# A gated recurrent layer with an expert layer on eight cores: loads packed, modulation folded into the input weights, the own half moved between the wz and wh products

## The chip, the cores and the metric

One Trainium2 chip, all eight cores. Each core runs the same program on its own 512 output tokens (half a sequence of 1024) and its own pair of experts. Nothing is exchanged between cores. The time is that of the slowest core, in microseconds of the device.

## What is computed

The reference, cut to what matters (4 sequences of 1024 tokens, 128 features, 512 expanded; 8 experts):

```python
mod = silu(c) @ wmod                      # six rows of 128 per sequence: sa, ca, ga, sb, cb, gb
h = layernorm(x) * (1 + ca) + sa
x_in, x_skip = silu(h @ W1 + b1), silu(h @ W2 + b2)
z, h_tilde = sigmoid(x_in @ Wz + bz), x_in @ Wh + bh
hs = scan over tokens of (1 - z) * hs + z * h_tilde
x = x + ga * ((x_skip + hs) @ Wo + bo)
h = layernorm(x) * (1 + cb) + sb
xa = layernorm(h, ln_g, ln_b) @ attn_w + attn_b + h
y = gelu(xa @ w1[e] + b1[e]) @ w2[e] + b2[e]      # expert e by position
x = x + gb * gelu(y @ next_w + next_b)
```

## The kernel before

All values lie feature by token, 128 features on the partitions. A core holds 1024 tokens of its sequence in eight tiles of 128: the **front half** (512 tokens ahead of its own, needed only to bring the scan's state up to the core's own tokens; zero for a core with a sequence's first half) and the **own half**. Matmuls run in fp16 with the weights and the moving values split in a high and a low part; a product is three matmuls, high by high, low by high, high by low (`product`, L919, L920, L923). Weights are scaled by WSCALE = 64 in their split.

Each engine follows a list written out by hand, and waits on semaphores. The order on TensorE (its list is at the end of the block of `tensor`) is: eight filler matmuls on zeros, the modulation columns (shift1, scale1; L1148), three fillers, four transposes of the normalised front half (L933), four fillers, the front half through w1 in twelve matmuls (`input_planes_high`, `input_planes_low`: L947, L951, L956), the modulation rows and the attention bias (L1154, L1155, L1162), the transposes of the own half, the own half through w1, the own half through w2 (`skip_planes`), the front half through wz (`gate_front`, 48 matmuls of 512 columns), through wh (`hidden_front`, 48), and then the own half through wz and wh in parts of 256, 128 and 128 tokens (`gate_plane`, `hidden_plane`), mixed with the output products. The last part, from attention to the experts, is a chain in which TensorE, ScalarE, VectorE and GpSimd take turns.

`modulated` (ScalarE, L406) writes the transposed normalised half twice, times scale1 plus shift1, once as fp16 (xm_hi) and once as fp32 (xm), each from PSUM; `modulated_low` (VectorE, L597) makes the low part from the two. `front_split` (VectorE, L601, L603) does the same for the front's xin. `split_hi` on GpSimd (L305) makes the high parts of wz and wh, ScalarE (L400) those of the others; `split_lo` (VectorE, L551) the low parts. `own_low` (GpSimd, L318) makes the low part of the own half's xin. `driven` and `scanned` (VectorE, L613, L631) form z times the hidden value and scan. The loads are issued by SP, apart from two by ScalarE (the second pair of x tiles and the modulation weights of shift1 and scale1), so that 15 tensors come in 21 transfers.

## Time and profile before

| | us |
|---|---|
| median of 2 runs | 87.02 (86.87 to 87.17) |
| the profiled execution's own time | 87.24 |
| its span on the slowest core (core 2) | 85.7 |
| spans of the eight cores | 82.6 to 85.7 |

| engine, core 2 | busy us | share of the span | instructions |
|---|---|---|---|
| PE | 75.6 | 88% | 612 |
| DVE | 67.5 | 79% | 188 |
| ACT | 45.9 | 53% | 107 |
| POOL | 32.9 | 38% | 53 |

PE is TensorE, DVE VectorE, ACT ScalarE, POOL GpSimd; SPq and ACTq are the sequencers that issue transfers. A row of a timeline gives the start in us from the span's first instruction, the busy time of the group, the engine, the line of the kernel, the operation, the tile written and those read, the shape, how many instructions it holds, and in brackets the idle time ahead of it with what ended it. Matmuls are pipelined, so a group's last one is counted some 0.16 us beyond the instant at which the next can issue. An fp32 matmul counts twice, since it runs in two passes. DMA loads end at about 21 us of the span.

### The profile page before, as it was taken

The numbers are of one execution on the slowest core, as the hardware profiler recorded it, in microseconds if no ns is written. First come the engines' busy times: TensorE is split into PE (matmuls) and PEld (weight loads), VectorE is DVE, ScalarE is ACT, GpSimd is POOL, SyncE is SP. The second block draws the span as 40 slices with busy tenths as digits, with TensorE's granted clock in tenths as the row PEclk, the third lists the DMA queues.
The fourth block names the chain that finished last, engine by engine and source line by source line (L and its number), as shares of the span: only waits on it lengthen the run. The fifth ranks groups of instructions, "written<-read, shape, count | busy, mean of one in ns | idle before, by whom it ended". The sixth has DMA issues, their size and how long they took to land.

```text
span 85.7 us, 2151 instructions; the slowest of 8 cores (82.6 to 85.7 us)
## 1 busy us (share of the span) xinstructions
PE 75.6 (88%) x612; PEld 49.8 (58%) x612; DVE 67.5 (79%) x188; ACT 45.9 (53%) x107; POOL 32.9 (38%) x53
## 2 busy tenths in 40 slices
PE   1999977486999999999999999999999947999950
PEld 0354414333444454444458888999999924788830
DVE  2086667799999978999999208997999999699950
ACT  0602625574999951995003650376277732579840
POOL 4036098993008990000000000336237655656500
PEclk9999999999999999999999999999999996599998
DMA  0998999993000000000000000000000000000012
GB/s 0 215 164 201 345 346 343 311 341 131 8 4 0 0 0 0 0 0 0 0 8 0 0 0 0 4 8 4 0 0 8 0 0 4 0 0 8 4 61 61
DMA packets 3467, 5.52 MB, mean 64 GB/s; under 512 B 512, under 2 KB 1792, under 8 KB 3456
## 3 DMA queue, kind: packets, MB, share of 16 engines
q1 hardware_dynamic: 3024, 5.06, 20.0%
q10 hardware_dynamic: 432, 0.33, 1.1%
q8 instruction: 5, 0.08, 0.3%
q14 instruction: 6, 0.05, 0.2%
HBM read 5.13 MB, written 0.26 MB: 63 GB/s over the span
## 4 chain that ended last, share of the span: by engine, by line
PE 60%; DVE 13%; issue 10%; DMA 8%; ACT 2%; SPq 1%; POOL 1%; DVEq 0%; ACTq 0%
PE bank L923 14%; PE bank L920 14%; PE bank L919 14%; DMA x_all<-x 8%; PE bank L956 2%; PE bank L1104 2%; DVE xm_lo L597 2%; DVE hs L631 2%; DVE bb L613 2%; PE bank L1086 2%; DVE stats L559 2%; PE bank L1109 1%; POOL rstd L312 1%; PE bank L1094 1%; PE bank L1087 1%
## 5 line engine op out<-in xcount | busy, mean ns | idle before, releaser
L324 POOL TENSOR_TENSOR s_lo<-wh_raw,s_hi 128x128 f16<-128x128 f32 (+1 forms) x10 | 6.1, 606 | 27.7 <-ACT s_hi L447 27.7
L919 PE MATMUL bank<-xin_hi,wh_hi 128*128 128x128 f16 (+2 forms) x64 | 15.9, 272 | 0.0
L920 PE MATMUL bank<-xin_hi,wh_lo 128*128 128x128 f16 (+2 forms) x64 | 15.9, 272 | 0.0
L923 PE MATMUL bank<-xin_lo,wh_hi 128*128 128x128 f16 (+2 forms) x64 | 15.9, 272 | 0.0
L919 PE MATMUL bank<-xin_hi,wz_hi 128*128 128x128 f16 (+2 forms) x64 | 15.9, 272 | 0.0
L920 PE MATMUL bank<-xin_hi,wz_lo 128*128 128x128 f16 (+2 forms) x64 | 15.9, 272 | 0.0
L923 PE MATMUL bank<-xin_lo,wz_hi 128*128 128x128 f16 (+2 forms) x64 | 15.9, 272 | 0.0
L434 ACT ACTIVATE z<-bank,cols_sb 128x128 f32<-128x128 f32 (+2 forms) x16 | 7.6, 474 | 9.1 <-PE bank L923 8.5
L312 POOL TENSOR_TENSOR rstd<-var_eps,minus_half 128x2 f32<-128x2 f32 (+1 forms) x10 | 7.2, 720 | 10.4 <-DVE var_eps L570 10.4
L613 DVE SCALAR_TENSOR_TENSOR bb<-bank,bh,z 128x128 f32<-128x128 f32 (+2 forms) x16 | 7.4, 464 | 4.2 <-PE bank L923 4.2
L318 POOL TENSOR_TENSOR xin_lo<-hs,xin_hi 128x512 f16<-128x512 f32 x4 | 6.4, 1623 | 5.9 <-ACT xin_hi L418 5.9
L928 PE MATMUL bank<-zeros 128*128 128x512 f16 x15 | 6.8, 620 | 1.9 <-DVE zeros L771 1.9
L447 ACT ACTIVATE s_hi<-wh_raw 128x128 f16<-128x128 f32 (+1 forms) x12 | 4.0, 345 | 7.9 <-DVE wh_raw L639 7.9
L436 ACT ACTIVATE a<-bank,minus_bz 128x128 f32<-128x128 f32 (+2 forms) x16 | 7.6, 475 | 0.0
L919 PEld LDWEIGHTS bank<-xin_hi,wz_hi 128*128 128x128 f16 x64 | 6.3, 98 | 2.2
L920 PEld LDWEIGHTS bank<-xin_hi,wh_lo 128*128 128x128 f16 x64 | 6.3, 98 | 2.1
L919 PEld LDWEIGHTS bank<-xin_hi,wh_hi 128*128 128x128 f16 x64 | 6.3, 98 | 2.1
L920 PEld LDWEIGHTS bank<-xin_hi,wz_lo 128*128 128x128 f16 x64 | 6.3, 98 | 2.1
L923 PEld LDWEIGHTS bank<-xin_lo,wz_hi 128*128 128x128 f16 x64 | 6.3, 98 | 2.1
L923 PEld LDWEIGHTS bank<-xin_lo,wh_hi 128*128 128x128 f16 x64 | 6.3, 98 | 2.1
L631 DVE TENSOR_TENSOR_SCAN hs<-a,bb 128x512 f32<-128x512 f32 x4 | 4.9, 1225 | 0.7 <-DVE bb L613 0.7
L551 DVE SCALAR_TENSOR_TENSOR wh_lo<-wh_raw,wh_hi 128x512 f16<-128x512 f32 x4 | 5.4, 1404 | 0.0
(155 smaller groups left out, 176.0 us busy)
## 6 DMA issues: line engine op xcount, KB each, us to landing
wz_raw<-wz SPq DMA_DIRECT2D x2, 512.0 KB, 8.9
wh_raw<-wh SPq DMA_DIRECT2D x2, 512.0 KB, 10.7
w_raw<-w SPq DMA_DIRECT2D x2, 256.0 KB, 5.9
up_raw<-up SPq DMA_DIRECT2D x2, 256.0 KB, 9.7
dn_raw<-dn SPq DMA_DIRECT2D x2, 256.0 KB, 9.5
x_all<-x SPq DMA_DIRECT2D x1, 256.0 KB, 6.8
wmod_sb<-wmod SPq DMA_DIRECT2D x1, 256.0 KB, 7.4
wo_raw<-wo SPq DMA_DIRECT2D x1, 256.0 KB, 10.0
```

Source lines behind the costliest of these rows:

```text
L312: nc.gpsimd.tensor_tensor(rstd[n][:, at], var_eps[n][:, at], minus_half[:, 0:len(tiles)], ALU.pow).then_inc(s_rstd[n], 1)
L318: nc.gpsimd.tensor_tensor(xin_lo[:, j, N:], xin_plane(1, j), xin_hi[:, j, N:], ALU.subtract).then_inc(s_xin_lo1, 1)
L324: nc.gpsimd.tensor_tensor(s_lo[:, j, at], s32[:, j, at], s_hi[:, j, at], ALU.subtract).then_inc(s_s_lo[p][j], 1)
L434: nc.scalar.activation(z[:, j, at], gate_bank(grp, j), ACT.Sigmoid, scale=UNSCALE, bias=cols[:, C_BZ + j:C_BZ + j + 1]).then_inc(s_z, 1)
L436: nc.scalar.activation(a[:, j, at], gate_bank(grp, j), ACT.Sigmoid, scale=-UNSCALE, bias=minus_bz[:, j:j + 1]).then_inc(s_a, 1)
L551: nc.vector.scalar_tensor_tensor(out=w_lo[n][:, at], in0=(source or raw[n])[:, at], scalar=WSCALE, in1=w_hi[n][:, at], op0=ALU.mult, op1=A ...
L613: nc.vector.scalar_tensor_tensor(out=bb[:, j, at], in0=hidden_bank(grp, j), scalar=bh64[:, j:j + 1], in1=z[:, j, at], op0=ALU.add, op1=ALU ...
L631: nc.vector.tensor_tensor_scan(hs[:, j, GROUPS[grp]], a[:, j, at], bb[:, j, at], state, ALU.mult, ALU.add).then_inc(s_scan, 1)
L919: nc.tensor.matmul(psum, w_hi[n][:, block, w_cols], v_hi, start=first, stop=False)
L920: nc.tensor.matmul(psum, w_lo[n][:, block, w_cols], v_hi, start=False, stop=False)
L923: return nc.tensor.matmul(psum, w_hi[n][:, block, w_cols], v_lo, start=False, stop=final)
L928: nc.tensor.matmul(psum[:], zeros[:, 0:P], zeros[:], start=True, stop=True)
```

## The change

What it does, by parts:

- **Loads.** The host puts the column vectors and the front half of x in one tensor (`lead`, 128 x 543), the own half in another (`own`, 128 x 512), shift1's and scale1's weights with w1 in a third (`first`, 128 x 768), the other four modulation blocks with attn_w and next_w in a fourth (`mid`, 128 x 768). The two bias rows come in one broadcast. All loads are issued by SP, in the order lead, first, wz's first half, own, w2, wz's second half, mid, wh's halves, rows, and then the others.
- **Modulation.** The normalised half is no longer multiplied and shifted. scale1 (times 64) is the scale of the split of w1 and w2, and shift1 goes through w1 and w2 in four one-column matmuls each, whose results are added to b1 and b2 (`shift_through`, `shifted_bias`). So ScalarE reads the transposed half from PSUM once (`turned1_high`), and VectorE forms its low part from PSUM.
- **xin of the front.** ScalarE makes it twice with Silu, as fp16 and as fp32 (`front_planes`), and VectorE no longer casts.
- **Order.** The front half's wz products follow its w1 products at once; in each block the high and low weights against the high values come first, for all four planes, then the low values. The modulation rows, w2's shift and the attention bias come behind wz's second block, the own half's transposes behind the third, and the own half through w1 and w2 behind the fourth. wh follows. VectorE's statistics and normalising of the own half move between its splits for wz.
- **Other engines.** wh's high part goes from GpSimd to ScalarE; GpSimd splits wz ahead of its two broadcasts. ScalarE's first sigmoids (`gate_planes(0)`) and VectorE's first four products and scans now come before the splits of the experts' weights. The mean of attn_w is subtracted between the first scan and the second, and its product sits in `hidden_front` ahead of plane 2's. Seven fillers, two and two stand where eight, three and four stood.

The diff, cut to its core:

```diff
 SP:
-            load_x(0)
-            sp.dma_start(cols[:], cols_d).then_inc(s_cols_in, 16)
-            load_weight("w1")
-            load_x(2)
-            sp.dma_start(wmod[:, 2 * D:], wmod_d[:, 2 * D:]).then_inc(s_wmod2_in, 16)
-            load_weight("wa")
+            sp.dma_start(lead[:, 0:COLS + LEAD_TILES * D], lead_d).then_inc(s_lead_in, 16)
+            sp.dma_start(packed["first"][:], first_d).then_inc(s_packed_in["first"], 16)
+            load_half("wz", 0)
+            sp.dma_start(lead[:, COLS + LEAD_TILES * D:], own_d).then_inc(s_own_in, 16)
             load_weight("w2")
-            load_weight("wz")
-            load_weight("wh")
+            load_half("wz", 1)
+            sp.dma_start(packed["mid"][:], mid_d).then_inc(s_packed_in["mid"], 16)
+            for k in range(2):
+                load_half("wh", k)
...
 GpSimd:
             rsqrt(1, 0, X_SETS[0])
             rsqrt(1, 1, X_SETS[1])
+            split_hi("wz", range(J))
...
-            split_hi("wz", range(J))
-            split_hi("wh", range(J))
...
 ScalarE:
+            def scaled_high(n):
+                act.wait_ge(s_mod1, 2)
+                act.wait_ge(s_raw[n][0], 16)
+                nc.scalar.activation(w_hi[n][:], raw[n][:], ACT.Copy, scale=scale1[:]).then_inc(s_w_hi[n], 1)
+
+            def turned1_high(half):
                 act.wait_ge(s_n1T_psum, half + 1)
-                act.wait_ge(s_mod1, 2)
-                for dst, made in ((xm_hi, s_xm_hi), (xm, s_xm)):
-                    nc.scalar.activation(dst[:, half * N:(half + 1) * N], turned1_bank[half][:], ACT.Identity, scale=scale1[:],
-                                         bias=shift1[:]).then_inc(made, 1)
+                nc.scalar.activation(xm_hi[:, half * N:(half + 1) * N], turned1_bank[half][:], ACT.Copy).then_inc(s_xm_hi, 1)
+
+            def front_planes():
+                act.wait_ge(s_b1, 1)
+                for j in range(J):
+                    act.wait_ge(s_xin_psum, j + 1)
+                    for dst, made in ((xin_hi[:, j, 0:N], s_xin_hi), (xin[:, j], s_xin)):
+                        nc.scalar.activation(dst, bank[j][:], ACT.Silu, scale=UNSCALE, bias=b1[:, j:j + 1]).then_inc(made, 1)
...
+            scaled_high("w1")
+            turned1_high(0)
+            front_planes()
+            scaled_high("w2")
+            hidden_weight_high()
+            turned1_high(1)
+            own_planes()
             skip_planes()
             own_high()
             load_table(ACT.Sigmoid)
+            gate_planes(0)
             for n in ("up0", "dn0", "wn", "up1", "dn1"):
                 split_hi(n)
...
 VectorE:
+            def turned1_low(half):
                 at = slice(half * N, (half + 1) * N)
-                dve.wait_ge(s_xm, half + 1)
-                nc.vector.tensor_tensor(xm_lo[:, at], xm[:, at], xm_hi[:, at], ALU.subtract).then_inc(s_xm_lo, 1)
+                dve.wait_ge(s_xm_hi, half + 1)
+                nc.vector.tensor_tensor(xm_lo[:, at], turned1_bank[half][:], xm_hi[:, at], ALU.subtract).then_inc(s_xm_lo, 1)
...
+            def shifted_bias(out, first, psum, ready, made):
+                dve.wait_ge(ready, 1)
+                nc.vector.tensor_tensor(out[:], psum, cols[:, first:first + J], ALU.add).then_inc(made, 1)
...
 TensorE:
+            def gate_front(i):
+                pe.wait_ge(s_w_lo["wz"], i + 1)
+                pe.wait_ge(s_xin_hi, i + 1)
+                for j in range(J):
+                    if i == 0 and j == J - 1:
+                        pe.wait_ge(s_b1, 1)
+                    for w in (w_hi, w_lo):
+                        nc.tensor.matmul(bank[4 + j][:], w["wz"][:, i, plane(j)], xin_hi[:, i, 0:N],
+                                         start=i == 0 and w is w_hi, stop=False)
+                pe.wait_ge(s_xin_lo, i + 1)
+                for j in range(J):
+                    mm = nc.tensor.matmul(bank[4 + j][:], w_hi["wz"][:, i, plane(j)], xin_lo[:, i, 0:N],
+                                          start=False, stop=i == J - 1)
+                    if i == J - 1:
+                        mm.then_inc(s_z_psum, 1)
...
+            def shift_through(n, psum, made):
+                pe.wait_ge(s_raw[n][0], 16)
+                pe.wait_ge(s_mod1, 2)
+                for j in range(J):
+                    mm = nc.tensor.matmul(psum[:, j:j + 1], raw[n][:, 0, plane(j)], shift1[:], start=True, stop=True)
+                mm.then_inc(made, 1)
...
             pe.wait_ge(s_zeros, 1)
-            keep_busy(bank[0], 8)
+            keep_busy(bank[0], 7)
             modulation()
-            keep_busy(bank[0], 3)
+            shift_through("w1", bank[7][:, 2:2 + J], s_b1_psum)
+            keep_busy(bank[0], 2)
             pe.wait_ge(s_ident, 1)
             transpose_n1(0)
-            keep_busy(bank[0], 4)
-            input_planes_high(0)
-            input_planes_low(0)
+            keep_busy(bank[0], 2)
+            front_planes()
+            gate_front(0)
+            gate_front(1)
             modulation_rows()
+            shift_through("w2", bank[1][:, 0:J], s_b2_psum)
             shift_through_attention()
+            gate_front(2)
+            pe.wait_ge(s_xin, J)
             transpose_n1(1)
-            input_planes_high(1)
-            input_planes_low(1)
+            gate_front(3)
+            own_planes()
             skip_planes()
-            gate_front()
             hidden_front()
```

The instructions at the places that matter. TensorE before, from its first matmul to the own half (zeros are the fillers, n is a normalised tile, w stands for w1):

```order
L928 MATMUL bank<-zeros 128x512 x8
L1148 MATMUL bank<-silu_c,wmod_sb 128x1 x2
L928 MATMUL bank<-zeros 128x512 x3
L933 MATMUL bank<-ident,n 128x128 x4
L928 MATMUL bank<-zeros 128x512 x4
L947 MATMUL bank<-xm_hi,w_hi 128x512 x4
L951 MATMUL bank<-xm_hi,w_lo 128x512 x4
L956 MATMUL bank<-xm_lo,w_hi 128x512 x4
L1154 MATMUL bank<-wmod_sb,silu_wide 128x384
L1155 MATMUL bank<-silu_c,wmod_sb 128x1
L1162 MATMUL bank<-wa_raw,lb_wide 128x128
L933 MATMUL bank<-ident,n 128x128 x4
```

TensorE of the change, from its first matmul to the end of the front half through w1 (first_sb holds the modulation weights and w1; w again stands for w1):

```order
L944 MATMUL bank<-zeros 128x512 x7
L1169 MATMUL bank<-silu_c,first_sb 128x1 x2
L1176 MATMUL bank<-shift,first_sb 128x1 x4
L944 MATMUL bank<-zeros 128x512 x2
L949 MATMUL bank<-ident,n 128x128 x4
L944 MATMUL bank<-zeros 128x512 x2
L958 MATMUL bank<-xm_hi,w_hi 128x512 x4
L962 MATMUL bank<-xm_hi,w_lo 128x512
L963 MATMUL bank<-xm_lo,w_hi 128x512
L962 MATMUL bank<-xm_hi,w_lo 128x512
L963 MATMUL bank<-xm_lo,w_hi 128x512
```

The modulation rows and the attention bias are gone from behind the front half, the four one-column matmuls of shift1 through w1 are new between modulation and transposes, and five fillers fewer stand there. The next piece is of TensorE of the change again, behind the second block of wz, where the own half now comes in (w_raw is w2, mid_sb the packed tensor with the other modulation weights and attn_w):

```order
L1000 MATMUL bank<-xin_lo,wz_hi 128x512 x4
L1183 MATMUL bank<-mid_sb,silu_wide 128x384
L1184 MATMUL bank<-silu_c,mid_sb 128x1
L1176 MATMUL bank<-shift,w_raw 128x1 x4
L1189 MATMUL bank<-mid_sb,lb_wide 128x128
L996 MATMUL bank<-xin_hi,wz_hi 128x512
```

And the piece behind the third block of wz, with the turning of the own half:

```order
L996 MATMUL bank<-xin_hi,wz_hi 128x512
L996 MATMUL bank<-xin_hi,wz_lo 128x512
L1000 MATMUL bank<-xin_lo,wz_hi 128x512 x4
L949 MATMUL bank<-ident,n 128x128 x4
L996 MATMUL bank<-xin_hi,wz_hi 128x512
```

Rows, w2's shift and the attention bias stand between the second block of wz and the third, the own half's four transposes between the third and the fourth.

VectorE of the change from its fourth product of z and the hidden value (bb) and its scan (hs), the last of the front half's, to the own half's first product:

```order
L626 SCALAR_TENSOR_TENSOR bb<-bank,bh,z 128x512
L644 SCALAR_TENSOR_TENSOR hs<-a,bb 128x512
L562 SCALAR_TENSOR_TENSOR up_lo<-up_raw,up_hi 128x512
L562 SCALAR_TENSOR_TENSOR dn_lo<-dn_raw,dn_hi 128x512
L562 SCALAR_TENSOR_TENSOR wn_lo<-mid_sb,wn_hi 128x128
L562 SCALAR_TENSOR_TENSOR up_lo<-up_raw,up_hi 128x512
L562 SCALAR_TENSOR_TENSOR dn_lo<-dn_raw,dn_hi 128x512
L562 SCALAR_TENSOR_TENSOR wa_lo<-mid_sb,wa_hi 128x128
L562 SCALAR_TENSOR_TENSOR wo_lo<-wo_raw,wo_hi 128x512
L836 TENSOR_SCALAR carry<-hs,lead_sb 128x4
L626 SCALAR_TENSOR_TENSOR bb<-bank,bh,z 128x256
```

Before, the same seven splits of weights stood ahead of the first product:

```order
L551 SCALAR_TENSOR_TENSOR up_lo<-up_raw,up_hi 128x512
L551 SCALAR_TENSOR_TENSOR dn_lo<-dn_raw,dn_hi 128x512
L551 SCALAR_TENSOR_TENSOR wn_lo<-wn_raw,wn_hi 128x128
L551 SCALAR_TENSOR_TENSOR up_lo<-up_raw,up_hi 128x512
L551 SCALAR_TENSOR_TENSOR dn_lo<-dn_raw,dn_hi 128x512
L551 SCALAR_TENSOR_TENSOR wa_lo<-wa_raw,wa_hi 128x128
L551 SCALAR_TENSOR_TENSOR wo_lo<-wo_raw,wo_hi 128x512
L613 SCALAR_TENSOR_TENSOR bb<-bank,bh,z 128x512
L631 SCALAR_TENSOR_TENSOR hs<-a,bb 128x512
```

The splits moved from ahead of the four products and scans to a place behind them, directly ahead of the second group's first product.

## Rows read from the trace of the kernel before

**Rows 1.** Summary of cores: the slowest one, span and mean granted clock.

```profile
core 2: 85.7 us, clock 0.977
```

**Rows 2.** Chain of waits, core 2: start, us, what.

```profile
18.82 1.10 DVE xm_lo L597
```

**Rows 3.** TensorE's timeline, core 2, start to second group.

```profile
5.32 0.99 PE L1148 MATMUL bank<-silu_c,wmod_sb 128*128 128x1 f32 x4
...
7.40 1.35 PE L933 MATMUL bank<-ident,n 128*128 128x128 f32 x4
8.54 1.80 PE L928 MATMUL bank<-zeros 128*128 128x512 f16 x4
10.18 1.03 PE L947 MATMUL bank<-xm_hi,w_hi 128*128 128x512 f16 x4
11.57 1.02 PE L951 MATMUL bank<-xm_hi,w_lo 128*128 128x512 f16 x4 [0.36 <-DVE w_lo L551]
13.44 1.02 PE L956 MATMUL bank<-xm_lo,w_hi 128*128 128x512 f16 x4 [0.85 <-DVE xm_lo L597]
...
15.39 0.60 PE L933 MATMUL bank<-ident,n 128*128 128x128 f32 x4
17.17 1.02 PE L947 MATMUL bank<-xm_hi,w_hi 128*128 128x512 f16 x4 [1.18 <-ACT xm_hi L406]
...
20.05 1.02 PE L956 MATMUL bank<-xm_lo,w_hi 128*128 128x512 f16 x4 [1.00 <-DVE xm_lo L597]
20.91 0.38 PE L919 MATMUL bank<-xm_hi,w_hi 128*128 128x512 f16 x1
...
44.45 0.27 PE L919 MATMUL bank<-xin_hi,wz_hi 128*128 128x256 f16 x1
```

**Rows 4.** ScalarE's timeline, core 2, own half's copies and table.

```profile
25.10 2.23 ACT L418 ACTIVATE xin_hi<-hs 128x512 f16<-128x512 f32 x4
27.36 1.28 ACT L396 ACT_TABLE_LOAD   x1
```

**Rows 5.** TensorE's timeline, core 1, start.

```profile
5.89 0.58 PE L1148 MATMUL bank<-silu_c,wmod_sb 128*128 128x1 f32 x4 [0.78 <-DMA wmod_sb<-wmod]
6.33 0.81 PE L928 MATMUL bank<-zeros 128*128 128x512 f16 x3
...
8.96 1.02 PE L947 MATMUL bank<-xm_hi,w_hi 128*128 128x512 f16 x4 [0.21 <-ACT xm_hi L406]
```

**Rows 6.** Instructions on w1's and w2's raw tiles, core 2 (durations in ns).

```profile
L276 SPq DMA_DIRECT2D w_raw<-w x2: 424/429/434, 2.0 to 3.9; - x2
...
L551 DVE SCALAR_TENSOR_TENSOR w_lo<-w_raw,w_hi x2: 693/892/1092, 10.7 to 17.8; 128x512 f16<-128x512 f32 x2
...
DMA to landing us min/median/max: 4.4/5.9/7.4
```

**Rows 7.** ScalarE's timeline, core 4, w1's conversion.

```profile
7.28 0.63 ACT L400 ACTIVATE w_hi<-w_raw 128x512 f16<-128x512 f32 x1 [2.64 <-DMA w_raw<-w]
```

**Rows 8.** TensorE's timeline, core 7, front half.

```profile
10.48 1.74 PE L947 MATMUL bank<-xm_hi,w_hi 128*128 128x512 f16 x4
```

**Rows 9.** Windows, core 2: busy times, granted clock, DMA share, GB/s.

```profile
2.50:5.00 2.50, 2.50 (x7) 0.76 (x5) 0.56 (x3) 1.25 (x3) 0.00 (x0) 1.00 1.08 238
```

**Rows 10.** The page's DMA issues, core 2: count, KB each, us to landing.

```profile
wz_raw<-wz SPq DMA_DIRECT2D x2, 512.0 KB, 8.9
```

**Rows 11.** VectorE's timeline, core 2, splits and products.

```profile
25.92 5.38 DVE L551 SCALAR_TENSOR_TENSOR wh_lo<-wh_raw,wh_hi 128x512 f16<-128x512 f32 x4
...
39.08 0.75 DVE L613 SCALAR_TENSOR_TENSOR bb<-bank,bh,z 128x512 f32<-128x512 f32 x1
...
41.14 0.73 DVE L613 SCALAR_TENSOR_TENSOR bb<-bank,bh,z 128x512 f32<-128x512 f32 x1
...
51.40 0.48 DVE L613 SCALAR_TENSOR_TENSOR bb<-bank,bh,z 128x256 f32<-128x256 f32 x1 [3.72 <-PE bank L923]
```

**Rows 12.** GpSimd's timeline, core 2, own half's low part.

```profile
25.93 6.38 POOL L318 TENSOR_TENSOR xin_lo<-hs,xin_hi 128x512 f16<-128x512 f32 x4 [5.87 <-ACT xin_hi L418]
```

More of the change, by code:

```diff
@@ L82, in dram_in @@
         return nc.dram_tensor(name, shape, F32, kind="ExternalInput").ap()
-    x_d = dram_in("x", [P, TILES * D])
-    cols_d = dram_in("cols", [P, COLS])
+    lead_d = dram_in("lead", [P, COLS + LEAD_TILES * D])
+    own_d = dram_in("own", [P, (TILES - LEAD_TILES) * D])
+    first_d = dram_in("first", [P, 2 * D + EXP])
+    mid_d = dram_in("mid", [P, 4 * D + 2 * D])
     rows_d = dram_in("rows", [1, ROWS * D])
-    wmod_d = dram_in("wmod", [P, 6 * D])
-    w_d = {n: dram_in(n, [P, b * c]) for n, (b, c) in WEIGHTS.items()}
+    w_d = {n: dram_in(n, [P, b * c]) for n, (b, c) in WEIGHTS.items() if n not in PACKED}
     out_d = nc.dram_tensor("out", [P, N], F32, kind="ExternalOutput").ap()
@@ L418, in own_high @@
                     nc.scalar.activation(xin_hi[:, j, N:], xin_plane(1, j), ACT.Copy).then_inc(s_xin_hi1, 1)
-            def skip_planes():
-                for j in range(J):
-                    act.wait_ge(s_skip_psum, j + 1)
-                    nc.scalar.activation(skip[:, j], bank[j][:], ACT.Silu, scale=UNSCALE,
-                                         bias=cols[:, C_B2 + j:C_B2 + j + 1]).then_inc(s_skip, 1)
             def gate_planes(grp, planes=range(J)):
@@ L782, in _ @@
-            for step in (statistics1, moments1, variance1):
-                step(2)
-                step(3)
-            split_lo("w1")
+            shifted_bias(b1, C_B1, bank[7][:, 2:2 + J], s_b1_psum, s_b1)
+            dve.wait_ge(s_mod1, 2)
+            split_lo("w1", scale=scale1[:])
+            turned1_low(0)
+            split_lo("wz", blocks=range(1))
+            front_low(0)
+            split_lo("wz", blocks=range(1, 2))
+            front_low(1)
+            dve.wait_ge(s_own_in, 16)
@@ L811, in _ @@
             attention_bias()
+            dve.wait_ge(s_bias, 2)
+            driven(0, 0)
+            scanned(0, 0)
+            dve.wait_ge(s_wa_mean, 1)
+            nc.vector.tensor_tensor(raw["wa"][:, 0], raw["wa"][:, 0], bank[3][:, 0:D], ALU.subtract).then_inc(s_wa_ready, 1)
+            for j in range(1, J):
+                driven(0, j)
+                scanned(0, j)
             for n in ("up0", "dn0", "wn", "up1", "dn1", "wa"):
@@ L814, in _ @@
             split_lo("wo", wo_gated)
-            dve.wait_ge(s_bias, 2)
-            for j in range(J):
-                driven(0, j)
-                scanned(0, j)
             dve.wait_ge(s_scan, J)
```

231 lines of the change are left out of this document (107 added, 124 removed).

## Prediction

> **What bounds the kernel now.** I read the summary of cores first: core 2 is the slowest and its span is the profiled one [rows 1]. Then the chain of waits, in which TensorE's matmuls make up most of the end; its only long pieces of other engines before 44 us are the waits for the two halves' split inputs, of which one is shown [rows 2]. Then TensorE's timeline, where the reader is to look at the gaps between one group's last issue and the next group's start [rows 3]. From 20.91 us on TensorE issues without a gap, one 512-column matmul every 0.216 us (four issue from 20.05 to 20.91, so twelve take 2.59 us), until the first 256-column matmul of the second token group at 44.45 us. I call that instant G. Everything behind G keeps its order on TensorE, so I take the rest as unchanged: 87.24 (the profiled execution) less 44.45 is 42.79 us.
>
> Between the first front matmul (10.18 us, I call it T) and G lie 34.27 us. Of these, front and own half take twelve matmuls each, 2 x 2.59; skip, wz and wh take 44.45 - 20.91 = 23.54; modulation rows, attention bias and four transposes run from 13.44 + 0.86 = 14.30 to about 15.85, 1.55 (the last row of them begins at 15.39). Together 30.27. The other 4.0 us are four stalls: before 11.57 for w1's low half, before 13.44 for the front's low input, before 17.17 for the own half's high input, before 20.05 for its low input [rows 3]. That is all the new order can win behind T.
>
> **The change, part by part.**
> *Stalls behind T.* The 48 wz products, 10.4 us, now begin as soon as one plane of xin has been made, and the own half's normalising and turning lie behind them. Four ScalarE passes of this size take 2.23, 0.56 apart [rows 4]; a plane now costs two passes (1.1 us) against 2.59 us of TensorE per wz block, so ScalarE stays ahead. The first plane's high half is ready about when the twelve front matmuls end. On VectorE each block needs a weight split (0.69 alone [rows 6]) and a low half of the same size; even with the own half's statistics between them it is ahead of TensorE by over 2 us from block 2 on. I take all four stalls as gone: -4.0. If the cover at block 0 failed, it would cost at most one ScalarE pass, 0.6.
> *Added products.* shift1 through w2: four one-column fp32 matmuls. The trace has such a pair: core 1 issues two (four passes) from 5.89 to 6.33, 0.44 at the fast level [rows 5]; four cost 0.88. T to G becomes 30.27 + 0.88 = 31.15 us.
> *The start of T.* This is where something is lost. Modulation waited for a 128 KB transfer and started at 5.32; now it waits for all of "first", 393 KB. The nearest row is w1: 256 KB, issued at 1.98 behind 400 KB, landed 4.4 us after issue, at 6.4 [rows 6]. "first" completes 671 KB against those 656 and is issued where the second SP transfer was, near 1.51. I take 1.51 + 4.4 = 5.9. The bounds are 5.3 (modulation's start now, if the transfer cost no more than the small one) and 7.3 (on core 4 the first conversion of w1 began at 7.28 [rows 7]).
> Behind it comes a chain that TensorE now runs in series: modulation 0.6, VectorE's two columns 0.35, w1's four bias columns 0.88, two filler matmuls 0.43, four transposes 0.65, and 1.1 from the last transpose through ScalarE's high half to T, as on core 1 (7.9 to 8.96) [rows 5]. Sum 4.0 at the fast level. The four normalisings end about 2.2 behind "first" and stay beside it.
> At the slow level the same chain is longer: modulation 0.99, four columns twice 0.88, 1.76, two fillers 0.85, transposes 1.14 (7.40 to 8.54), and the same VectorE and ScalarE parts with their sends, 1.65. Sum 6.4 [rows 3].
> *Which level.* On core 1 three fillers take 0.81, the fast level. On core 2 the four at 8.54 take 1.80, 0.43 each: its TensorE stays at 1.2 GHz until about 10. On core 7 the four front matmuls take 1.74 instead of 1.03, behind gaps and one-column work [rows 3, 5, 8]. The new program has seven fillers, which end near 4.9, and then nothing until 5.9, followed by one-column matmuls: more idle time than any core has now. The granted clock in the row of 2.5 to 5.0 us reads 1.00 [rows 9], so I go by durations. The Trainium skill ("TensorE: Matmul & The Clock Gate", Part 1, "What's actually happening") says that the slow state is the default and activity releases it; taken alone it speaks against opening a gap here, and the trace agrees, by the 1.80 of core 2 and the 1.74 of core 7. Because eight cores start differently and the slowest sets the time, I take the slow chain for that one: T = 5.9 + 6.4 = 12.3, and 0.3 more for front matmuls that still run slow (core 7's four lost 0.7): 12.6 in effect. That is 2.4 later than 10.18.
> *Loads.* The second queue is given up and several transfers are fused. In 2.5 to 5.0 us core 2 moves 238 GB/s with the engines' share at 1.08 [rows 9], so I count only issue time, and that is hidden. "mid" is wanted near T + 7.8, 20 us. Its last byte is the 2600th KB; now wz's are the 2000th and 2512th, issued at 4.4 and 4.8 and landing 8.9 later [rows 10], so I expect it at 14 to 17. A price for the packed load by page alone: the Trainium skill ("DMA: Bandwidth & Descriptors", Specifications) gives an HBM limit of about 358 GB/s per core; an estimate from it moves 671 KB in 1.9 us instead of 2.8 at the row's rate, and the sum would come out 0.9 lower.
> *The later order.* wh's conversion goes from GpSimd to ScalarE (four passes, about 2.3) in a stretch where ScalarE has only waits; the transfer wait for wh stands ahead of the own half's high input on ScalarE, which is wanted 13 us behind T. The weight splits for the experts move behind the first scans on VectorE. Now driven(1,0) waits 3.72 us for TensorE, at 51.40 = G + 6.95 [rows 11]. In the new order VectorE can start its first scan only when ScalarE has made z: skip's last pass, four copies 2.23, a table load 1.28 [rows 4], z 0.6, so 5.3 behind the end of skip's matmuls, or G - 5.3. Four pairs of product and scan at 2.06 (39.08 to 41.14) [rows 11], 0.2 for wa, and 3.4 of splits end at about G + 6.6, and the carry column 0.2 later. It just fits: cost 0, with 0.15 of cover left.
>
> **Sum.** -4.0 + 0.88 + 2.4 = -0.7: G = 12.6 + 31.15 = 43.75, and 43.75 + 42.79 = 86.5. The profiled execution stood 0.2 above the median of the runs (87.02), so I say **86.4**.
>
> **The rivals.**
> *The front holds its clock (faster).* If the clock is kept or comes back sooner on all cores, or "first" lands nearer 5.3, T is 5.9 + 4.0 = 9.9 on a core, 11 with half the slow surcharge on the slowest. G = 11.0 + 31.15 = 42.15, plus 42.79 and less the 0.2 is 84.7; with every core at the fast level it would be 83.6. For it: core 1 kept the fast level across 0.78 us of idle time [rows 5]. Against it: core 7 and the longer gap.
> *Late transfers (no change or a little more).* "first" lands at 7.2 on one core as w1 does on core 4; T in effect 13.9, G 45.05, time 87.6 (less the 0.2).
> *VectorE behind GpSimd (slower).* The four wh splits take 5.38 next to GpSimd's own_low (6.38), against 0.69 each alone [rows 11, 12]. own_low now runs just before and beside the first scans. If two of the 1.2 us scans and the product between them each wait for one such GpSimd pass (about 0.95), the wa subtraction arrives 0.7 late for wh's last plane and VectorE is about 2 late at driven(1,0), of which TensorE's wait for its free bank hides 0.3. Together +2.4, on the forecast 88.8; it decides for slower from there on. Against it: ScalarE feeds own_low every 0.57 us from about 3.7 us earlier, so GpSimd should be nearly done.
>
> **How the numbers follow.** Forecast 0.45 (own range 85.7 to 87.3), clock held 0.30, late transfers 0.13, VectorE 0.12. The time is the likeliest one's, 86.4. The range 84.5 to 88.3 leaves out the best clock case below and the worst VectorE case above, under 2 in 10. Two per cent, about what a measurement of this kernel tells from no change, is 85.28 below and 88.76 above. The clock case lies mostly below it (0.27), and some of the forecast (0.03): faster 0.30. Half of the VectorE case and some of the late transfers lie above: slower 0.10. Within: 0.60.
>
> **What the new profile would show.** No gap over 0.3 us on TensorE between the first front matmul and G, and 31 us between them; if 33 or more, the stalls were not removed. First front matmul at 11 to 13 us, with the fillers before it at 0.43 each on the slowest core; at 10 or earlier the clock case holds. Modulation at 5.9. wh's low splits at 0.69 each. driven(1,0) within 0.3 of G + 6.95, and last result less G at 39.2 as now; a larger difference speaks for the VectorE case. The forecast is wrong above all if the slowest core's start isn't set by the slow level.

## The result, and the profile after

| | before | after |
|---|---|---|
| median of the runs | 86.98 (86.16 to 87.80, 10 runs) | 88.39 (87.40 to 89.00, 11 runs) |
| ratio, 95% interval | 1 | 1.0166 (1.0112 to 1.0220) |
| the profiled execution | 87.24 | 88.68 |
| its slowest core's span | 85.7 (core 2) | 87.1 (core 1) |
| spans of the eight cores | 82.6 to 85.7 | 83.6 to 87.1 |

The change made the kernel 1.7% slower (1.1 to 2.2%); I had forecast 86.4 with a range of 84.5 to 88.3. Ratios, and the span columns in the table of experiments, leave out executions in which one die ran over 1% longer than the other at a lower clock, or which took over 1.5% more than their kernel's fastest.

From the first matmul to the front half the change has eleven fillers where there were fifteen: four fewer, not five, and three of them behind modulation. The summary of cores of the changed kernel comes first (core, span, mean granted clock); it answers to [rows 1].

```profile
core 1: 87.1 us, clock 0.980
core 2: 83.6 us, clock 0.958
core 4: 86.8 us, clock 0.950
```

The chain of waits on core 1, its first 20 us (start, us, what). In place of [rows 2], where the half's split inputs were waited for, the chain up to 7.09 us is now one transfer of 5.60, and behind it nearly everything is TensorE:

```profile
1.49 5.60 DMA first_sb<-first
7.09 0.24 issue
7.33 1.00 PE bank L1169 x4
...
8.79 1.84 PE bank L1176 x8
10.63 0.88 PE bank L944 x2
11.51 0.85 PE bank L949 x4
12.36 0.85 PE bank L944 x2
13.21 1.85 PE bank L958 x4
15.06 0.43 PE bank L962
```

TensorE's timeline of the same core, which answers to [rows 3]:

```profile
7.33 0.98 PE L1169 MATMUL bank<-silu_c,first_sb 128*128 128x1 f32 x4 [2.31 <-DMA first_sb<-first]
8.79 1.84 PE L1176 MATMUL bank<-shift,first_sb 128*128 128x1 f32 x8 [0.48 <-DVE scale L790]
...
13.20 1.86 PE L958 MATMUL bank<-xm_hi,w_hi 128*128 128x512 f16 x4
14.86 0.63 PE L962 MATMUL bank<-xm_hi,w_lo 128*128 128x512 f16 x1
...
16.37 0.38 PE L962 MATMUL bank<-xm_hi,w_lo 128*128 128x512 f16 x1
...
45.79 0.27 PE L935 MATMUL bank<-xin_hi,wz_hi 128*128 128x256 f16 x1
```

The reader is to see three things. Modulation starts at 7.33, behind 2.31 us in which TensorE had nothing. The front half's 512-column matmuls issue every 0.43 us, the 1.2 GHz level, until 16.14 and only then every 0.216 us. And between T (13.20) and G (45.79) there is no gap left: the four stalls of [rows 3] are gone. G - T is 32.59 us, of which 1.45 is that slow stretch.

Clock and traffic on core 1 while "first" lands, and in the slow stretch (busy times of PE, PEld, DVE, ACT, POOL; granted clock, DMA share, GB/s):

```profile
2.00:4.00 2.00, 2.00 (x6) 0.62 (x5) 0.00 (x0) 0.73 (x2) 0.00 (x0) 1.00 0.92 230
4.00:6.00 2.00, 1.02 (x3) 0.11 (x1) 1.59 (x9) 0.20 (x1) 0.56 (x1) 1.00 1.00 119
...
14.00:16.00 2.00, 2.00 (x6) 0.73 (x5) 0.45 (x1) 0.00 (x0) 2.00 (x4) 1.00 1.05 320
```

VectorE's timeline of core 1, against [rows 11]:

```profile
28.99 2.49 DVE L562 SCALAR_TENSOR_TENSOR wh_lo<-wh_raw,wh_hi 128x512 f16<-128x512 f32 x4
...
40.73 0.75 DVE L626 SCALAR_TENSOR_TENSOR bb<-bank,bh,z 128x512 f32<-128x512 f32 x1 [5.56 <-ACT z L447]
...
51.90 0.68 DVE L562 SCALAR_TENSOR_TENSOR wo_lo<-wo_raw,wo_hi 128x512 f16<-128x512 f32 x1
52.51 0.22 DVE L836 TENSOR_SCALAR carry<-hs,lead_sb 128x4 f32<-128x4 f32 x1
52.87 0.48 DVE L626 SCALAR_TENSOR_TENSOR bb<-bank,bh,z 128x256 f32<-128x256 f32 x1
```

The splits of wh take 0.62 each instead of 5.38 for four, the products start 5.06 before G, and driven(1,0) comes at G + 7.08, 0.13 behind its place before. GpSimd's own_low, the rival's ingredient, now costs 4.50 instead of 6.38 [rows 12] and is over before the first scan:

```profile
37.11 4.50 POOL L318 TENSOR_TENSOR xin_lo<-hs,xin_hi 128x512 f16<-128x512 f32 x4 [12.37 <-ACT xin_hi L437]
```

One more difference lies in the last part. On cores 3, 4 and 6 the last result comes 40.6 to 40.8 behind G; on the other five, 39.4 to 39.6; before, 38.5 to 39.4. The windows of core 4 after:

```profile
70.00:74.00 4.00, 3.12 (x21) 2.05 (x22) 3.77 (x19) 0.98 (x4) 2.53 (x5) 0.65 0.01 2
74.00:78.00 4.00, 4.00 (x25) 3.14 (x24) 2.44 (x11) 2.45 (x7) 2.15 (x5) 0.50 0.01 4
```

and of core 2 before:

```profile
70.00:74.00 4.00, 3.03 (x21) 1.97 (x22) 3.89 (x20) 0.96 (x4) 2.65 (x6) 0.69 0.01 2
74.00:78.00 4.00, 4.00 (x41) 3.30 (x39) 3.14 (x12) 3.17 (x10) 2.25 (x4) 0.88 0.01 4
```

The granted clock (third column from the right) stays at half for longer on those cores. Core 1, which is the slowest, has 39.39, so this did not set the profiled time. In other executions it may have: in four of the nine behind the ratio the slowest core's mean granted clock is 0.95, the value of cores 3 and 4 here, whose front matmuls were nearly all fast; before, it was so in 12 of 48. So the start is what the profiled execution lost by, and it is not shown that the whole 1.7% of the median is the start's.

### The profile page after: what moved, and what is told of

Same layout as the page of the kernel before. It is cut to its first block, busy times and chain, and to the rows that moved or that the text cites. A ratio compares the mean times of both kernels' runs of the same rounds, so it can differ in the third digit from the quotient of the medians.

```text
span 87.1 us, 2181 instructions; the slowest of 8 cores (83.6 to 87.1 us)
## 1 busy us (share of the span) xinstructions
PE 77.6 (89%) x624; PEld 52.5 (60%) x624; DVE 61.3 (70%) x186; ACT 48.9 (56%) x113; POOL 28.1 (32%) x49
## 4 chain that ended last, share of the span: by engine, by line
PE 81%; DMA 6%; issue 4%; DVE 4%; ACT 1%; SPq 0%; DVEq 0%; ACTq 0%
PE bank L935 14%; PE bank L936 14%; PE bank L939 14%; PE bank L996 8%; DMA first_sb<-first 6%; PE bank L1000 4%; PE bank L1176 3%; PE bank L1125 2%; PE bank L958 2%; PE bank L944 2%; PE bank L1115 2%; PE bank L1107 2%; PE bank L949 1%; PE bank L1108 1%; PE bank L962 1%
## 5 line engine op out<-in xcount | busy, mean ns | idle before, releaser
L939 PE MATMUL bank<-xin_lo,wz_hi 128*128 128x128 f16 (+1 forms) x48 | 9.8, 237 | 0.0
L935 PE MATMUL bank<-xin_hi,wz_hi 128*128 128x128 f16 (+1 forms) x48 | 9.8, 237 | 0.0
L936 PE MATMUL bank<-xin_hi,wz_lo 128*128 128x128 f16 (+1 forms) x48 | 9.8, 237 | 0.0
L447 ACT ACTIVATE z<-bank,lead_sb 128x128 f32<-128x128 f32 (+2 forms) x16 | 7.6, 475 | 2.8 <-PE bank L939 2.6
L318 POOL TENSOR_TENSOR xin_lo<-hs,xin_hi 128x512 f16<-128x512 f32 x4 | 4.5, 1157 | 12.4 <-ACT xin_hi L437 12.4
L944 PE MATMUL bank<-zeros 128*128 128x512 f16 x11 | 5.2, 624 | 1.9 <-DVE zeros L784 1.9
L996 PE MATMUL bank<-xin_hi,wz_hi 128*128 128x512 f16 x16 | 6.1, 379 | 0.0
L996 PE MATMUL bank<-xin_hi,wz_lo 128*128 128x512 f16 x16 | 6.1, 379 | 0.0
L476 ACT ACTIVATE xin<-bank,lead_sb 128x128 f32<-128x128 f32 (+1 forms) x12 | 4.3, 404 | 1.7 <-PE bank L1115 1.7
L413 ACT ACTIVATE xm_hi<-bank 128x512 f16<-128x512 f32 x2 | 1.2, 597 | 7.2 <-PE bank L949 7.2
## 6 DMA issues: line engine op xcount, KB each, us to landing
dn_raw<-dn SPq DMA_DIRECT2D x2, 256.0 KB, 11.5
```

Source lines behind the costliest of these rows:

```text
L318: nc.gpsimd.tensor_tensor(xin_lo[:, j, N:], xin_plane(1, j), xin_hi[:, j, N:], ALU.subtract).then_inc(s_xin_lo1, 1)
L447: nc.scalar.activation(z[:, j, at], gate_bank(grp, j), ACT.Sigmoid, scale=UNSCALE, bias=cols[:, C_BZ + j:C_BZ + j + 1]).then_inc(s_z, 1)
L935: nc.tensor.matmul(psum, w_hi[n][:, block, w_cols], v_hi, start=first, stop=False)
L936: nc.tensor.matmul(psum, w_lo[n][:, block, w_cols], v_hi, start=False, stop=False)
L939: return nc.tensor.matmul(psum, w_hi[n][:, block, w_cols], v_lo, start=False, stop=final)
L944: nc.tensor.matmul(psum[:], zeros[:, 0:P], zeros[:], start=True, stop=True)
```

## The experiments

Three theories of the loss. **Arrival**: modulation waits for all of "first", 1.4 us later than I took it. **Clock**: the idle time that this opens, with the one-column work behind it, keeps TensorE at 1.2 GHz or puts it back there, and the new order has no stalls left that would hide it. **Series chain**: w1's shift columns now stand between modulation and the transposes. T and G are as in the prediction. Every ratio is against runs of the kernel before made with it; "counted" says how many of the executions the ratio and the spans rest on. Then come the median of all executions, in brackets that of the kernel before beside them, the median of all eight cores' spans, and that of the slowest core's.

| kernel | ratio (95%) | counted | median us, all | median core | slowest core |
|---|---|---|---|---|---|
| before | 1 | 48 of 72 | | 84.5 | 85.6 |
| after | 1.0166 (1.0112 to 1.0220) | 9 of 12 | 88.39 (86.98) | 85.6 | 86.8 |
| e1, load split | 1.0008 (0.9972 to 1.0044) | 9 of 10 | 87.34 (87.44) | 85.0 | 85.8 |
| e2, 11 fillers | 1.0073 (1.0014 to 1.0133) | 5 of 10 | 88.40 (87.44) | 84.7 | 86.7 |
| e3, bias columns late | 1.0106 (1.0060 to 1.0153) | 10 of 10 | 88.06 (87.44) | 85.4 | 86.6 |
| e4, 14 fillers | none | 2 of 4 | 87.42 (87.22) | 83.3 | 85.2 |
| e5, split, 9 fillers | none | 1 of 4 | 87.34 (87.22) | 83.4 | 84.3 |
| e6, as e5, bias late | 0.9981 (0.9940 to 1.0021) | 8 of 12 | 87.07 (87.22) | 83.5 | 85.2 |
| e7, fillers in every gap | 0.9813 (0.9738 to 0.9888) | 2 of 4 | 86.67 (87.43) | 83.2 | 84.3 |
| e8, as e7, split | 0.9785 (0.9715 to 0.9855) | 3 of 6 | 86.07 (87.43) | 83.2 | 84.4 |
| e9, as e8, bias late | 0.9834 (0.9757 to 0.9911) | 2 of 4 | 85.37 (87.09) | 82.8 | 83.6 |
| b1, before, modulation waits for w1 | 0.9990 (0.9920 to 1.0060) | 3 of 10 | 89.23 (87.44) | 84.7 | 85.6 |
| b2, before, 3 fillers | 1.0044 (0.9993 to 1.0095) | 8 of 10 | 87.30 (87.22) | 84.6 | 85.7 |
| b3, before, 11 fillers | 0.9985 (0.9930 to 1.0039) | 4 of 4 | 87.31 (87.43) | 84.4 | 85.8 |

e4 and e5 are read from their traces alone.

**e1: the modulation weights as a transfer of their own, on ScalarE's queue.**

```diff
-            sp.dma_start(packed["first"][:], first_d).then_inc(s_packed_in["first"], 16)
+            sp.dma_start(packed["first"][:, 2 * D:], first_d[:, 2 * D:]).then_inc(s_w1_in, 16)
...
+            nc.scalar.dma_start(packed["first"][:, 0:2 * D], first_d[:, 0:2 * D]).then_inc(s_packed_in["first"], 16)
```

> The changed kernel with one edit: the two modulation blocks (128 KB) come in a transfer of their own on ScalarE's queue, as before the change, and w1 (256 KB) behind the lead on SP; 'first' is no longer waited for as a whole. Theory A (modulation waits for all of 'first'): modulation starts at 5.2 to 5.9 on every core instead of 5.6 to 7.3, G of the slowest core falls from 45.8 to about 44.3, time 86.7 to 87.2. Rival (the clock or the serial chain sets the start, and the landing is hidden): time stays at 88.4 within 0.5.

Measured 87.34 us (before on that chip: 87.44). Modulation starts at 4.8 to 6.0 on the eight cores, against 5.6 to 7.3 after the change. That wins back the whole loss against before, but not the 4.0 us of stalls: T lies at 9.5 to 12.4 (10.4 to 13.2 after the change, both with a median of 11.5) and G - T at 31.6 to 32.5. TensorE's timeline on core 3, the slowest, shows why:

```profile
5.55 0.98 PE L1171 MATMUL bank<-silu_c,first_sb 128*128 128x1 f32 x4 [0.53 <-ACT silu_c L497]
7.51 1.84 PE L1178 MATMUL bank<-shift,first_sb 128*128 128x1 f32 x8 [0.98 <-DVE scale L792]
...
11.92 1.86 PE L960 MATMUL bank<-xm_hi,w_hi 128*128 128x512 f16 x4
```

Modulation is on time and T is still late: all of it runs at 0.43 a matmul, with only 0.53 us of idle time ahead of modulation. So the slow level does not need the gap of 2.31. The Trainium skill ("Perfetto Trace Analysis", DMA Optimizations) says that larger transfers use the memory's bandwidth better, and also that splitting may let some transfers start sooner. Here the second decides, by these starts.

**e2: eleven fillers ahead of modulation instead of seven.** The load stays packed.

```diff
-            keep_busy(bank[0], 7)
+            keep_busy(bank[0], 11)
```

> The changed kernel with eleven fillers ahead of modulation instead of seven, nothing else: TensorE stays busy until 5.9 (fast) or 6.6 (slow). Theory B (the idle stretch ahead of modulation costs the clock level): from modulation to the first front matmul the slow cores take 4.1 to 4.5 us instead of 5.9, time 1.2 lower, 87.2. Rival A (the landing of 'first' alone): the chain stays at 5.9 on cores where 'first' lands late, time 88.4 or 0.3 more where fillers still run when it lands.

Measured 88.40. This run has both outcomes in one execution. Five cores kept 2.4 GHz: T 3.7 to 3.8 behind modulation, G - T 31.14, spans 81.9 to 82.2. On the three where modulation started at 7.3 or later front matmuls ran slow: spans 85.4 to 87.1. Core 7 had not left the slow level (modulation 0.99); cores 3 and 5 had, and fell back behind modulation. Core 5:

```profile
1.87 4.32 PE L944 MATMUL bank<-zeros 128*128 128x512 f16 x11 [1.87 <-DVE zeros L784]
7.66 0.58 PE L1169 MATMUL bank<-silu_c,first_sb 128*128 128x1 f32 x4 [1.47 <-DMA first_sb<-first]
8.71 1.63 PE L1176 MATMUL bank<-shift,first_sb 128*128 128x1 f32 x8 [0.47 <-DVE scale L790]
```

Modulation still took 0.58, the fast level, and the columns behind it 1.63, the slow one. The windows of that core show the grant going (last three columns: granted clock, DMA share, GB/s):

```profile
8.00:10.00 2.00, 1.52 (x11) 1.47 (x11) 1.27 (x6) 0.72 (x1) 0.00 (x0) 0.73 0.96 178
10.00:12.00 2.00, 2.00 (x9) 1.47 (x10) 0.91 (x2) 0.00 (x0) 0.28 (x1) 0.50 0.64 231
```

So the order itself is worth what I had worked out on a core that stays fast, and the time is that of the worst core: 88.40 where Theory B said 87.2.

**e3: w1's shift columns behind the transposes.** They replace two fillers there; two stand ahead of the transposes. On VectorE the sum with b1 moves behind w1's low split.

```diff
-            shift_through("w1", bank[7][:, 2:2 + J], s_b1_psum)
             keep_busy(bank[0], 2)
             pe.wait_ge(s_ident, 1)
             transpose_n1(0)
-            keep_busy(bank[0], 2)
+            shift_through("w1", bank[7][:, 2:2 + J], s_b1_psum)
```

> The changed kernel with shift1 through w1 (four one-column matmuls) behind the front's transposes, where two fillers stood, and the bias added behind w1's low split on VectorE. Theory C (this step is serial in the start chain): modulation to first front matmul falls by 1.7 us on slow cores (0.9 on fast ones), the time by 1.0 to 1.7, to 86.7 to 87.4. Rival: VectorE's normalising is the longer branch beside it, and the gain is below 0.5, time 88.0 or more.

Measured 88.06. T comes 4.0 to 4.7 behind modulation (5.87 on core 1 after the change), but G - T is now 32.5 to 33.7 instead of 31.2 to 32.6, and the slowest core's G is 45.65 against 45.79. Core 1:

```profile
7.52 0.98 PE L1169 MATMUL bank<-silu_c,first_sb 128*128 128x1 f32 x4 [2.50 <-DMA first_sb<-first]
...
11.95 1.87 PE L958 MATMUL bank<-xm_hi,w_hi 128*128 128x512 f16 x4
...
16.59 0.63 PE L963 MATMUL bank<-xm_lo,w_hi 128*128 128x512 f16 x1
17.02 0.45 PE L996 MATMUL bank<-xin_hi,wz_hi 128*128 128x512 f16 x1
```

No stall came back. All twelve front matmuls are slow instead of seven, since the fast level comes only at about 17, though T is 1.3 earlier. So the series chain is real (1.4 us at the slow level) but by itself not worth its 1.0 to 1.7 of time: here the work moved forward only ran slowly for longer.

**b1 and b2: the same two things put into the kernel before.** b1 adds a wait for w1 to modulation; b2 leaves three fillers of eight (the second pair of lines).

```diff
+                pe.wait_ge(s_raw["w1"][0], 16)
...
-            keep_busy(bank[0], 8)
+            keep_busy(bank[0], 3)
```

> The kernel before with one edit: modulation also waits until w1 has landed (loads untouched). Theory A: modulation starts at 6.4 to 7.3 instead of 5.3 to 5.9, first front matmul about 1.2 later or more by a lower clock, G follows for the cores whose later waits don't hide it; time 0.5 to 1.5 above before. Rival (the start is covered by the later waits for the own half's input): no change within 0.3.

> The kernel before with three fillers ahead of its modulation instead of eight; nothing else. They end at 3.2, so 2.1 us of idle time open ahead of modulation, as on the slowest core of the changed kernel, while every transfer stays where it is. If the idle time costs the clock: T - modulation goes from 3.6 to 4.9 up to about 6.2, front matmuls run slow, T later by 1.3, and the time is 1.5 to 2.5 us longer, ratio 1.02 to 1.03. If the clock is not decided by it: 87.0, ratio 1.00.

b1's ratio rests on three of ten executions, while the median of all ten is 89.23 against 87.44, so the ratio decides little. Its trace (an execution of 89.33, read here for its start and not for its time) says more. Modulation starts at 6.4 to 8.5, against 5.3 to 5.9 before; the median T is 1.9 later (11.1 for 9.2), the median G 1.1 later (44.5 for 43.4), the latest G 45.28 for 44.45. Core 3 of b1:

```profile
7.88 0.98 PE L1149 MATMUL bank<-silu_c,wmod_sb 128*128 128x1 f32 x4 [2.44 <-DMA w_raw<-w]
...
12.52 1.82 PE L947 MATMUL bank<-xm_hi,w_hi 128*128 128x512 f16 x4
14.18 1.03 PE L951 MATMUL bank<-xm_hi,w_lo 128*128 128x512 f16 x4
15.04 1.03 PE L956 MATMUL bank<-xm_lo,w_hi 128*128 128x512 f16 x4
...
18.77 1.02 PE L947 MATMUL bank<-xm_hi,w_hi 128*128 128x512 f16 x4 [1.18 <-ACT xm_hi L406]
```

The two stalls inside the front half are used up, and the rest of the lateness goes through to G. The stall of 1.18 stays: it stands at 1.18 on all eight cores of before, b1, b2 and b3, whatever T is, because it follows TensorE's own transposes. It hides nothing.

b2 gives 87.3 us, ratio 1.0044. My expectation for it failed, and this taught me most. Core 0 of b2:

```profile
6.00 0.98 PE L1148 MATMUL bank<-silu_c,wmod_sb 128*128 128x1 f32 x4 [2.69 <-DMA wmod_sb<-wmod]
...
10.63 1.50 PE L947 MATMUL bank<-xm_hi,w_hi 128*128 128x512 f16 x4
11.97 1.03 PE L951 MATMUL bank<-xm_hi,w_lo 128*128 128x512 f16 x4
12.83 1.03 PE L956 MATMUL bank<-xm_lo,w_hi 128*128 128x512 f16 x4
```

TensorE idles 2.69 us ahead of modulation and starts slow, T is 0.40 later than on the same core of before, and yet G is at 43.45 instead of 43.72. The stall of 0.85 that core 0 of before had ahead of its low-input products, at 13.16, is gone from b2: a TensorE that comes later finds its inputs made. Over the eight cores the median T is 1.0 later than before (10.3 for 9.2), and the median G the same (43.4). So the old order hides about 1 us of a late or slow start, by the stalls that wait for other engines, and by b1 not 2 us. The new order, by removing them, puts every such microsecond on the path.

**e4: fourteen fillers; e5: split load and nine; e6: as e5 with the columns late.** Edits as above with these numbers; in e6 three fillers stand between modulation and transposes.

> The changed kernel with fourteen fillers ahead of the modulation instead of seven. With eleven, five cores stayed at the fast level and the three on which first landed at 7.3 or later fell back. If the idle time ahead of modulation is what lowers the clock: fourteen cover landings up to about 6.8 to 7.8, all cores run fast behind it, T about 3.8 behind modulation, G - T 31.1 on every core, about 85.4 us (ratio 0.98), the slowest core being the one on which first lands last. If the late landing alone counts and the clock does not: as with the change, 88.4 us. If the fillers themselves now delay modulation: modulation starts at their end on every core and the time is 1 us above the first case.

> The changed kernel with the modulation weights in a transfer of their own on ScalarE's queue (as in the split run) and nine fillers instead of seven. Both causes removed: modulation at 5.3 to 6.0 on every core and no idle time ahead of it, T - modulation 3.8 to 4.0, G - T 31.1, last result - G 38.8 to 39.4: about 84.2 us, ratio 0.965. If only arrival mattered: 87.3 us as in the split run.

> As the run before, and w1's shift columns behind the transposes of the front instead of ahead of them (three fillers between modulation and transposes, none behind). If the series chain through w1 costs on the path at the fast level: T 0.4 to 0.8 earlier, about 83.6 us. If T then waits for w1 itself (its high half, or its arrival) on the slowest core, or a stall comes back behind T as in the late-bias run: the same as the run before, 84.2 us.

In e4 seven cores have spans of 82.5 to 83.7 with modulation as late as 7.8, six of them at G - T 31.14. One, core 5, falls back to 0.43 a matmul behind its transposes and has 85.5; the time was 87.4. It had 0.20 us of idle time ahead of modulation, and core 7 with 0.63 kept the fast level, so that gap alone does not decide. In e5 modulation starts at 5.2 to 5.9, but w1 lands later than that, so 0.48 to 1.40 us of idle time lie behind modulation instead of ahead of it, and on seven cores the clock is low at or just ahead of T; spans to 85.7, time 87.3. e6 measured 87.1; where its T is early (8.9 on core 5), TensorE waits 1.03 for wz's first low half and 1.12 for GpSimd's `silu_wide`. All three miss what I expected (85.4, 84.2, 83.6 or 84.2). I build on e5 and e6 only what e7 and e8 put to the test: that gaps and one-column work between modulation and T have to be covered too.

**e7: fillers in every gap, the load as it is; e8: the same with the split load.** The diff is e7's; e8 has 9 for its 13 and 5 for the 2 behind modulation.

```diff
-            keep_busy(bank[0], 7)
+            keep_busy(bank[0], 13)
             modulation()
+            keep_busy(bank[0], 2)
             shift_through("w1", bank[7][:, 2:2 + J], s_b1_psum)
             keep_busy(bank[0], 2)
             pe.wait_ge(s_ident, 1)
             transpose_n1(0)
-            keep_busy(bank[0], 2)
+            keep_busy(bank[0], 4)
```

> The changed kernel with its loads as they are (first in one transfer) and fillers in every gap of the start: thirteen ahead of modulation, two behind it, two behind the shift columns, four behind the transposes. At the fast level they fit in the gaps (0.48 and 0.41) and cost under 0.3 us. If the clock falls because of idle time and one-column work between modulation and T: no core falls back behind modulation, T about 4.0 behind it, G - T 31.1 on every core, slowest span 84 us, time 85.5 (ratio 0.98). If the falls come whatever the gaps are: one or two cores at 85.5 to 87 as with fourteen fillers, time 87.4.

> As the run before, with the modulation weights in their own transfer on ScalarE's queue: nine fillers ahead of modulation, five behind it to cover w1's landing at 6.6 to 7.9, two and four as there. If arrival and clock together are the loss: T 9.9 to 10.5 on every core, G 41.1 to 41.7, time 84.2 to 84.8, ratio 0.965 to 0.975. If the falls come whatever the gaps are: 87 us, ratio 1.00, as with nine fillers alone.

Measured 86.67 (before there: 87.43), ratio 0.9813, and 86.07, ratio 0.9785. The other two executions of e7 took 87.01 and 89.18, with a slowest core of 85.5 and 87.6, so this start is better and not safe. Core 3 of e7's profiled execution is one of seven alike:

```profile
7.43 0.60 PE L1169 MATMUL bank<-silu_c,first_sb 128*128 128x1 f32 x4
7.89 0.59 PE L944 MATMUL bank<-zeros 128*128 128x512 f16 x2
8.50 1.02 PE L1176 MATMUL bank<-shift,first_sb 128*128 128x1 f32 x8
...
11.43 1.02 PE L958 MATMUL bank<-xm_hi,w_hi 128*128 128x512 f16 x4
...
42.57 0.27 PE L935 MATMUL bank<-xin_hi,wz_hi 128*128 128x256 f16 x1
```

Modulation is later here (7.43) than on core 1 after the change (7.33), T is 1.8 earlier, G 3.2 earlier. G - T is 31.14 on seven cores. Only core 5, with 0.64 idle ahead of modulation, fell back, for 84.8 against 82.5 to 83.3. The latest G is 44.02 for 45.79 after the change. That is 1.77 of the 2.35 us between the two profiled executions; the other 0.58 lie behind G, where e7 takes 38.8 to 39.1 and no core is below 1.00 from 70 to 78 us. Whether the start or chance spared it the half-clock stretch is open.

The split load on top brings 0.3% more, inside the intervals, but the time understates it. In e8 the median G is 0.6 earlier than in e7 (41.7 for 42.3), although cores 1 to 3 now wait 0.24 to 1.48 us for wz's first low half; its G lies at 41.4 to 42.2, near what I expected. Its time does not (84.2 to 84.8), since all eight cores pass the half-clock stretch and take 39.4 to 40.8 behind G. So by these two traces a late "first" still costs some 0.6 us at G once TensorE stays fast. The Trainium skill ("Perfetto Trace Analysis", Matmul Optimizations) says that the matmul engine scales its power with its use, so matmuls should execute back to back. The trace agrees, by 0.59 for two fillers here against 1.01 on core 1 after the change.

**b3: eleven fillers in the kernel before.** Edit as for e2.

> The kernel before with eleven fillers ahead of modulation instead of eight, nothing else. If fillers by themselves made a kernel faster, this one would gain as the changed kernel with its fillers does. I expect none of it: modulation starts up to 0.7 later, the stalls behind T take up the difference, the time stays within 0.5 us of 87.2 (ratio 0.995 to 1.005).

87.31, ratio 0.9985. T lies at 9.0 to 9.5 on six cores, G at 42.4 to 44.1 where before had 41.9 to 44.5. Fillers alone gain nothing in the old order. Among these runs they pay only with the new one.

**e9: as e8, with w1's columns behind the transposes.** Five fillers behind modulation, two ahead of the columns.

> The fast version (split load; nine fillers ahead of modulation, five behind it) with w1's shift columns behind the transposes instead of ahead of them, and two fillers between. If the series chain from modulation through w1's columns to the transposes is on the path once the clock holds: T at 9.2 to 9.8 instead of 9.4 to 10.75, and G 0.6 earlier, time 85.3 or ratio 0.970. If T then meets later suppliers (wz's first low split, which needs wz's arrival, and the modulation rows' wide input made behind wz's splits on GpSimd; both showed as waits of 1.0 to 1.1 on one core with the late bias and T at 8.9): G - T grows by what T gained, G stays at 41.4 to 41.9, time 86.0, ratio 0.98.

Measured 85.37 (before there: 87.09), ratio 0.9834; it and e8 can't be told apart. All four of its executions (84.76 to 86.09) lie below all seven of before beside it (86.69 to 87.57), which makes it the firmest of the gains. All eight cores are at the fast level from the transposes on, T at 9.5 to 10.6, G - T 31.5 on all (0.3 more than 31.14, a wait for the low input), G 41.0 to 42.0, spans 81.7 to 83.2. The later suppliers that I feared cost nothing at this T.

For the three theories this means: **arrival** is shown as one part, by the latest G of e1 (43.99 for 45.79) and by b1's later G, though e1 also has no long half-clock stretch (39.3 to 39.7 behind G), which may have helped its time; **clock** is shown as the other part, by the fast cores of e2 and e4 and the starts of e7 to e9; the **series chain** shortens the way to T in e3 but earned nothing there, and e9 does not tell its worth either.

## Why the prediction was wrong

**Stalls behind T (-4.0) and w2's columns (+0.88): right.** The 31.15 that I worked out for G - T is 31.14 wherever the clock holds (five cores of e2, seven of e7). After the change it is 31.2 to 32.6, the excess being slow front matmuls. Of the four stalls the one of 1.18 could be removed but had hidden nothing.

**The start of T (+2.4): the failed step, mis-sized in two of its terms.** On core 1:

| term | forecast | measured |
|---|---|---|
| modulation starts | 5.9 | 7.33 |
| modulation to T, slow level | 6.4 | 5.87 |
| slow front matmuls | 0.3 | 1.44 (32.59 less 31.15) |
| from G to the end | 42.79 | 42.89 (88.68 less 45.79) |

Together +1.43 - 0.53 + 1.14 + 0.10 = +2.14, which takes the 86.54 of the sum to 88.68. The first: I wrote "1.51 + 4.4 = 5.9" for the landing of "first", from w1's row on core 2 [rows 6], though w1's conversion on core 4 [rows 7] spoke for 7.3 and the slowest core sets the time. "first" took 5.6 us on core 1. I had counted on 238 GB/s [rows 9]; between 4 and 6 us that core moved 119 with the engines' share at 1.00. By the figure of the Trainium skill ("DMA: Bandwidth & Descriptors", Specifications), about 358 GB/s per core, the landing would have been earlier still; the trace goes the other way, by these 119. The second: I took the low clock to end soon behind T, as on core 7 [rows 8], and it lasted to 16.14.

**Which level: right in kind.** That the slowest core runs the start at 1.2 GHz held. My ground for it, a longer gap followed by one-column work, is borne out in part: e1's core 3 is as slow behind a gap of 0.53, e4's core 5 falls back behind one of 0.20, and more fillers kept five cores of e2, seven of e4 and seven of e7 fast. What I did not ask is what the stalls had been absorbing: b2 shows that the old order takes about 1 us of a slow start for nothing, b1 that it does not take 2. The sum does not go wrong by this, since it goes from the new T, but the lateness of T counts in full there, and I sized it too low.

**The late-transfers rival** had the mechanism: "first" at 7.2, T in effect 13.9, 87.6. It measured 7.33, 14.64 (45.79 less 31.15) and 88.4; the 0.8 above its 87.6 is above all the longer slow stretch. I gave it 13 in 100; since one core in eight suffices, it should have been the forecast. **The clock-held rival** (84.7, or 83.6 with all cores fast) did not happen, but e7 to e9 show what it is worth: medians of 85.8, 86.0 and 85.1 over the executions counted.

**The later order (0): nearly right.** driven(1,0) came 0.13 later with no idle time ahead of it: the cover of 0.15 was gone. **VectorE behind GpSimd: refuted**, by own_low's place and by scans of 1.22 as before. **Loads (0): right** behind modulation; no wait for "mid" or wh shows on TensorE.

**The tail:** not fully as before. The half-clock stretch near 70 to 78 us is longer on three cores and costs them 1.2, without setting the profiled time. In the traces of this change's variants the way from G to the last result takes 38.5 to 38.8 us without such a stretch, 39.3 to 39.9 with one and 40.6 to 40.9 with a long one. No experiment was aimed at it, and what brings it on stays open.

## What to carry to other kernels

A stall on the critical engine that waits for another engine's own work is also a buffer for a late or slow start ahead of it; a stall that follows the critical engine's own result, as the 1.18 here, is none. Before counting a removal as gain, ask which lateness the stall hides now, on the slowest core and not on the median one. Where a packed transfer gates the first real work, price its landing from the worst core's row. And where TensorE must wait at the start, cover every gap up to the first dense block with matmuls on zeros, those behind the first wait too: here that took the ratio from 1.017 to 0.981, though one core can still fall back, and some of the gain lies behind G. With the load split and the columns late as well (e9, 0.983) every execution was faster than before.
